# Batch 0's first eight heads scored in float32 from head-masked Q, and the loads of the first steps reordered

## The diff under test

Heads 0 to 7 of batch 0 are no longer scored from the stacks. ScalarE writes eight copies of Q, each with the rows of all other heads set to zero (scale and bias come from sums over the identity matrix), and TensorE takes each against the whole float32 K, over 128 rows. Only heads 8 to 15 of batch 0 go through DRAM, and all of it is issued by the one queue. Mask bias 0 moves ahead of x's turn. Three bias pieces are loaded ahead of the stacks, x 1 ahead of the second; x 2 and 3, the rows and the experts' table follow the stacks, and x 4 to 7, the second weights, the down and the up weights follow batch 1's bias. Batch 1's norm, projections and parts move into heads 1 to 5 of step 0; the expert products, with the table now in the hidden buffer, move behind head 11 of step 0, and the products with the up weights behind head 3 of step 1.

```diff
-    EARLY = 3 * QT
+    WHOLE = 8
...
-        expert_sb = PT[0:A + 1, :, :, :].rearrange("p n t s -> p (n t s)")[:, 0:expert.shape[1]]
+        expert_sb = hid[0:A + 1, :, :].rearrange("p b s -> p (b s)")[:, 0:expert.shape[1]]
+        q_head = x3T
+        head_rows = sb("head_rows", [P, H])
+        head_scale = sb("head_scale", [P, H])
+        head_bias = sb("head_bias", [P, H])
...
+        def qk_exact(b):
+
+            return u[:, 0:2, :] if b == 0 else qkf
+
...
             load_bias(0, 0)
+            load_x(1)
             load_bias(0, 1)
-            for b in range(1, B):
-                load_x(b)
-            sp.dma_start(rows_sb[:, :, :], rows.rearrange("(o r) d -> o r d", o=1).to_broadcast([P, 3, D])
-                         ).then_inc(sm["rows_in"], 16)
-            sp.dma_start(expert_sb, expert).then_inc(sm["expert_in"], 16)
+            load_bias(0, 2)
...
                 for i in range(NPARTS):
                     sp.dma_start(kparts_dram[b % 2, :, i].rearrange("j d h s -> (d h) j s"),
                                  parts[:, 1, :, :]).then_inc(parts_out[1], 16)
-                if b >= 1:
-                    sp.wait_ge(sm["parts_ready"], 2 * b + 2)
-                    sp.dma_start(qparts_dram[b % 2].rearrange("i d h s -> (d h) i s"),
-                                 parts[:, 0, :, :]).then_inc(parts_out[0], 16)
+                sp.wait_ge(sm["parts_ready"], 2 * b + 2)
+                sp.dma_start(qparts_dram[b % 2].rearrange("i d h s -> (d h) i s"),
+                             parts[:, 0, :, :]).then_inc(parts_out[0], 16)
                 if b >= 2:
                     sp.wait_ge(sm["scores_done"], H * (b - 1))
+                h0 = WHOLE if b == 0 else 0
                 sp.wait_ge(parts_out[1], 16 * NPARTS * (b + 1))
-                h1 = G if b == 0 else H
-                sp.dma_start(kstack[0:KROWS, b % 2, 0:h1, :].rearrange("p h s -> p (h s)"),
-                             kparts_dram[b % 2].rearrange("j i d h s -> (j i d) (h s)")[:, 0:h1 * S]
-                             ).then_inc(sm["first_in"] if b == 0 else k_in[b % 2], 16)
-                if b >= 1:
-                    sp.wait_ge(parts_out[0], 16 * (b + 1))
-                    for j in range(NPARTS):
-                        sp.dma_start(qstack[j * NPARTS * HD:(j + 1) * NPARTS * HD, b % 2, :, :]
-                                     .rearrange("p h s -> p (h s)"),
-                                     qparts_dram[b % 2].rearrange("i d h s -> (i d) (h s)")
-                                     ).then_inc(q_in[b % 2], 16)
+                sp.dma_start(kstack[0:KROWS, b % 2, h0:H, :].rearrange("p h s -> p (h s)"),
+                             kparts_dram[b % 2].rearrange("j i d h s -> (j i d) (h s)")[:, h0 * S:H * S]
+                             ).then_inc(k_in[b % 2], 16)
+                sp.wait_ge(parts_out[0], 16 * (b + 1))
+                for j in range(NPARTS):
+                    sp.dma_start(qstack[j * NPARTS * HD:(j + 1) * NPARTS * HD, b % 2, h0:H, :]
+                                 .rearrange("p h s -> p (h s)"),
+                                 qparts_dram[b % 2].rearrange("i d h s -> (i d) (h s)")[:, h0 * S:H * S]
+                                 ).then_inc(q_in[b % 2], 16)
                 if b == 0:
-                    sp.wait_ge(sm["first_in"], 16 * (NPARTS + 1))
-                    sp.dma_start(kstack[0:KROWS, 0, G:H, :].rearrange("p h s -> p (h s)"),
-                                 kparts_dram[0].rearrange("j i d h s -> (j i d) (h s)")[:, G * S:H * S]
-                                 ).then_inc(k_in[0], 16)
-                for g in range(2 if b == 0 else 1, NG):
+                    sp.dma_start(rows_sb[:, :, :], rows.rearrange("(o r) d -> o r d", o=1).to_broadcast([P, 3, D])
+                                 ).then_inc(sm["rows_in"], 16)
+                    load_x(2)
+                for g in range(3 if b == 0 else 1, NG):
                     load_bias(b, g)
                 if b == 0:
+                    load_x(3)
+                    sp.dma_start(expert_sb, expert).then_inc(sm["expert_in"], 16)
+                if b == 1:
+                    for i in range(4, B):
+                        load_x(i)
                     sp.dma_start(wts_sb[:, 6 * D:], wts[:, 6 * D:]).then_inc(sm["w2_in"], 16)
                     sp.dma_start(down_sb[:, 0:A], down).then_inc(sm["down_in"], 16)
                     sp.dma_start(up_sb[:, :], up).then_inc(sm["up_in"], 16)
...
-            rstd1_out(QT, EARLY)
-            rstd1_out(EARLY, B * QT)
-            adapter_ones()
+            rstd1_out(QT, 2 * QT)
+            drain = {(0, 3): [(qk_rest_out, 1)], (0, 4): [(qk_part3, 1, 1), (qk_part3, 1, 0)],
+                     (0, 10): [(rstd1_out, 2 * QT, 4 * QT)], (1, 10): [(hid_pads, 1)], (1, 12): [(rstd1_out, 4 * QT, B * QT)]}
             for n in range(-1, B):
                 for h in range(H):
                     c = item(n, 0)
@@ -419,8 +427,10 @@
                         mask_scores(c, h + AHEAD)
                     for f, back in table.get(h, []):
                         c = item(n, back)
-                        if c is not None and (back != -1 or c > 0):
...
-                    for dst in (qkf[:, w, :], parts[:, w, 0, :]):
+                    for dst in (qk_exact(b)[:, w, :], parts[:, w, 0, :]):
                         nc.scalar.activation(dst, src, ACT.Identity, bias=bias, scale=scale
                                              ).then_inc(sm["qk_ready"], 1)
...
+            def q_heads(b):
+
+                act.wait_ge(sm["head_set"], 3)
+                for h in range(WHOLE):
+                    nc.scalar.activation(q_head[:, h, :], q_bank(b)[:, 0:S], ACT.Identity, bias=head_bias[:, h:h + 1],
+                                         scale=head_scale[:, h:h + 1]).then_inc(sm["q_head_ready"], 1)
...
-            drain = {(-1, 10): [(first_q_stack, 0)],
-                     (0, 14): [(adapter_out, 0), (adapter_out, 1)],
+            drain = {(-1, 3): [(q_heads, 0)],
+                     (0, 2): [(x1T_out, 1)], (0, 3): [(qk_out, 1)],
+                     (1, 4): [(adapter_out, 0), (adapter_out, 1)],
...
+            mask_bias(0)
...
+            dve.wait_ge(sm["idf_in"], 16)
+            nc.vector.tensor_reduce(head_rows[:, :], idf[:, :].rearrange("p (d h) -> p h d", h=H),
+                                    mybir.AxisListType.X, ALU.add).then_inc(sm["head_set"], 1)
+            dve.wait_ge(sm["head_set"], 1)
+            dve.wait_ge(sm["qbias_set"], 1)
+            nc.vector.tensor_scalar(head_scale[:, :], head_rows[:, :], QS, None, ALU.mult).then_inc(sm["head_set"], 1)
+            nc.vector.tensor_scalar(head_bias[:, :], head_rows[:, :], qbias[:, 0:1], None, ALU.mult
+                                    ).then_inc(sm["head_set"], 1)
...
-            stats1(QT, EARLY)
-            stats1(EARLY, B * QT)
-            dve.wait_ge(sm["wsel_mm"], 1)
-            nc.vector.tensor_copy(wsel[0:A, :, 0:A].rearrange("o b a -> o a b"),
-                                  MC[0:A, 0:A * B].rearrange("o (a b) -> o a b", b=B)
-                                  ).then_inc(sm["wsel_ready"], 1)
-            nc.vector.tensor_copy(wsel[0:A, :, A], MC[0:A, A * B:A * B + B]).then_inc(sm["wsel_ready"], 1)
+            stats1(QT, 2 * QT)
+
...
-            drain = {(0, 15): [(halve_w2, 0)],
+            drain = {(0, 1): [(norm1, 1)], (0, 3): [(domains, 0)], (0, 5): [(qk_part2, 1)], (0, 7): [(v_out, 0)],
+                     (0, 9): [(stats1, 2 * QT, 4 * QT)], (0, 13): [(wsel_out, 0)],
+                     (1, 8): [(stats1, 4 * QT, 6 * QT)], (1, 10): [(stats1, 6 * QT, B * QT)],
+                     (1, 14): [(halve_w2, 0)],
...
-                        pe.wait_ge(sm["first_in"], 16 * (NPARTS + 1))
-                if h == (G if n == 0 else 0):
+                whole = n == 0 and h < WHOLE
+                if whole:
+                    pe.wait_ge(sm["q_head_ready"], h + 1)
+                    pe.wait_ge(sm["qk_ready"], 1)
...
+                    if whole:
+                        last = mm(bank[:, t * S:(t + 1) * S], q_head[:, h, t * P:(t + 1) * P], qk_exact(0)[:, 1, :],
+                                  start=not on_pe, stop=(not on_pe or t == QT - 1))
+                        continue
...
+            def expert_weights(n):
+
+                pe.wait_ge(sm["expert_in"], 16)
+                pe.wait_ge(sm["dom_ready"], 6)
+                pe.wait_ge(sm["ada_ready"], 2)
...
-            drain = {(0, 13): [(adapter_weights, 0), (adapter_weights, 1)],
+            drain = {(0, 2): [(turn_z1, 1)], (0, 3): [(project_qk, 1)], (0, 6): [(project_v, 0)],
+                     (0, 11): [(expert_weights, 0)],
+                     (1, 3): [(adapter_weights, 0), (adapter_weights, 1)],
```

(99 more changed lines are left out.)

## The program it belongs to

```python
emb = silu(sin_emb(timestep)) @ W_ada + b_ada
scale, shift = split(emb[:, None, :], 2)
x = ln(src) * (1 + scale) + shift                      # 8 x 256 x 128
q, k, v = (x @ Wq + bq), (x @ Wk + bk), (x @ Wv + bv)   # 16 heads of 8
scores = einsum('bhqd,bhkd->bhqk', q / sqrt(8), k) + attention_bias   # bias: 8 x 16 x 256 x 256
probs = softmax(where(src_mask, -inf, scores))
x = x + (einsum('bhqk,bhkd->bhqd', probs, v) @ Wo + bo)
x = x + (gelu2((ln(x) * g2 + beta2) @ W1 + b1) @ W2 + b2)
# adapter: A = 32, 16 experts, one chosen for each batch by its domain
hidden = gelu(x @ down_W.T + down_b)
hidden = hidden @ expert_W[d].T + expert_b[d] + domain_emb[d]
x = x + hidden @ up_W.T + up_b
out = ln(x) * ln_gamma + ln_beta
```

## The kernel as it stood

| | before |
|---|---|
| median of 3 runs | 267.44 us (262.36 to 269.38) |
| profiled execution | 264.47 us, span 262.7 us |
| TensorE busy | 224.4 us, 85% |
| VectorE busy | 205.4 us, 78% |
| ScalarE busy | 188.0 us, 72% |
| expert products (L1073) | 3.80 us, from 19.82 |
| one float32 product 128x256 (L926, at 61.29) | 0.60 us |
| a head's two bf16 products (L953, at 60.63) | 0.38 us |
| expert weights times up weights (L1086) | 1.93 us, from 49.94 |
| head 4 of step 1 begins (L950) | 62.71 us |

### Its profile

How to read it: one execution, slowest core, us unless ns; L and a number is a source line. 1 busy time by engine, 2 the same in 40 slices (tenths; PEclk the granted TensorE clock), 3 DMA queues, 4 the chain that set the end, 5 groups by cost and what they waited for, 6 DMA issues and landing times.

```text
span 262.7 us, 5939 instructions
## 1 busy us (share of the span) xinstructions
PE 224.4 (85%) x1867; PEld 173.0 (66%) x1896; DVE 205.4 (78%) x912; ACT 188.0 (72%) x408; POOL 84.0 (32%) x112
## 2 busy tenths in 40 slices
PE   0507459969988999999999999999999999998991
PEld 0306247756766777777777777787777768866871
DVE  3783528767998699869887988799879897964896
ACT  2420508758878987988798889878987877687580
POOL 3627205022603440362027112801280250010572
PEclk9999957979999999999999999999999999999998
DMA  4993998799589969977997799679977960000005
GB/s 127 327 262 81 220 329 268 170 303 332 151 178 303 335 186 214 348 228 204 214 335 236 192 240 343 211 183 246 341 220 181 297 204 0 2 2 2 0 17 143
DMA packets 55602, 53.68 MB, mean 204 GB/s; under 512 B 4546, under 2 KB 53987, under 8 KB 54564
## 3 DMA queue, kind: packets, MB, share of 16 engines
q1 hardware_dynamic: 54956, 52.53, 71.4%
q10 hardware_dynamic: 616, 0.79, 1.2%
HBM read 45.97 MB, written 7.34 MB: 203 GB/s over the span
## 4 chain that ended last, share of the span: by engine, by line
PE 58%; issue 15%; DVE 8%; DMA 6%; POOL 6%; SPq 5%; ACT 1%; DVEq 0%; POOLq 0%; ACTq 0%
PE bank L910 20%; PE bank L981 10%; PE bank L953 9%; PE bank L1034 6%; PE bank L950 4%; PE bank L1049 4%; SPq L216 3%; POOL F L339 3%; DMA qstack<-qparts_dram 3%; DMA x_sb<-in_x 2%; DMA qparts_dram<-parts 2%; DVE F L736 1%; PE bank L1059 1%; DVE x_sb L872 1%; POOL rstd L349 1%
## 5 line engine op out<-in xcount | busy, mean ns | idle before, releaser
L736 DVE CUSTOM_DVE_ANT_0 F<-bank,F 128x256 f32<-128x256 f32 x256 | 96.8, 419 | 36.0 <-PE bank L953 35.8
L504 ACT ACTIVATE PT<-bank 128x512 f32<-128x512 f32 x128 | 73.1, 589 | 23.2 <-PE bank L910 22.3
L910 PE MATMUL bank<-idf,F 128*128 128x128 f32 x512 | 79.1, 278 | 0.7 <-ACT PT L504 0.7
L910 PEld LDWEIGHTS bank<-idf,F 128*128 128x128 f32 x512 | 61.5, 144 | 4.5 <-issue 2.4
L514 ACT ACTIVATE F<-F,mx 128x256 f32<-128x256 f32 x128 | 57.8, 502 | 8.0 <-DVE mx L736 7.4
L953 PE MATMUL bank<-kstack,qstack 72*128 72x256 bf16 x256 | 51.2, 282 | 3.4 <-DMA kstack<-kparts_dram 1.5
L748 DVE TENSOR_SCALAR F<-F,mx 128x256 f32<-128x256 f32 x128 | 42.1, 371 | 0.0
L339 POOL TENSOR_TENSOR F<-F,maskb 128x512 f32<-128x512 f32 x32 | 37.2, 1172 | 3.2 <-DMA F<-in_fside 3.1
L953 PEld LDWEIGHTS bank<-kstack,qstack 72*128 72x128 bf16 x256 | 25.9, 102 | 16.2 <-issue 2.1
L950 PE MATMUL bank<-maskb,idb 128*128 128x512 bf16 x67 | 27.2, 406 | 10.0 <-DMA qstack<-qparts_dram 9.6
L347 POOL TENSOR_SCALAR rstd<-mv 128x2 f32<-128x2 f32 (+2 forms) x16 | 3.6, 226 | 100.4 <-DVE mv L792 88.0
(11 more groups left out here) (127 smaller groups left out, 309.0 us busy)
## 6 DMA issues: line engine op xcount, KB each, us to landing
F<-in_fside SPq DMA_DIRECT2D x32, 1024.0 KB, 11.8
kparts_dram<-parts SPq DMA_DIRECT2D x24, 192.0 KB, 2.5
kstack<-kparts_dram SPq DMA_DIRECT2D x7, 576.0 KB
qstack<-qparts_dram SPq DMA_DIRECT2D x21, 192.0 KB
qparts_dram<-parts SPq DMA_DIRECT2D x7, 192.0 KB, 3.0
x_sb<-in_x SPq DMA_DIRECT2D x8, 128.0 KB, 6.6
out<-x_sb SPq DMA_DIRECT2D x3, 256.0 KB, 2.3
mask_sb<-in_mask SPq DMA_DIRECT2D x8, 64.0 KB, 9.5
```

Of the source, the lines that this page charges most:

```text
L504: nc.scalar.activation(PT[:, k % NPT, :, :], ZB[k % 2][:, :].rearrange("p (t q) -> p t q", t=QT), ACT.Exp, scale=(-1.0 if center_engine(h) ...
L736: last = nc.vector.tensor_tensor_reduce(out=F[:, r, h % G, t, :], in0=SB[h % 2][:, t * S:(t + 1) * S], in1=F[:, r, h % G, t, :], scale=1.0 ...
L910: return mm(dst, src, idf[:, :], start=start, stop=stop, is_transpose=True)
```

## On the chip

The edit cost 1.4% of the run time.

The changed kernel takes 267.77 us (267.2 to 268.83, 4 runs) against 265.93 us of the kernel before; the ratio is 1.014, with a 95% interval of 1.0082 to 1.0198. It is 1.4% slower, where 262.5 us was forecast and a gain held to be likelier than a loss.

A forecast was written before the change was run, and what follows sets the result against it. TensorE bounds from about 85 us; in the first 60 it mostly waits for transfers. Of 5 to 7 us sooner, 3 survive, less a low clock: about 264 from 267.44, 261.5 from 264.47; taken 262.5 us, range 256 to 268.

The forecast's parts named there:

- step 1 be ready 5 to 7 us sooner: Start of step 1: the earlier first score and removed wait, less added TensorE and VectorE work, bring it some 5 to 7 us sooner.
- the adapter's up weights would land near 57: End of batch 1's load chain: last bias lands near 54, up weights near 57, with TensorE long waiting.
- head 4 of step 1 start near 59 to 60: Step 1 after 1.93 us of up-weight products: head 4 starts there against 62.71, 3 us gained.
- a low clock takes back part: TensorE after the wait for the up weights: a low clock takes back part of the 3 us; no separate size given.
- the first score would start near 14.0: Step 0: masked Q needs only ACT's copies, so the first score comes near 14.0 instead of 25.33, 11.3 us earlier.
- the wait in step 0 for the heads whose stacks come later: Step 0: TensorE's wait of 6.5 us that ends at 36.00 goes.
- The eight float32 heads: Step 0 on TensorE: 1.2 us per head against 0.38 in bf16, at most 6.6 us for eight heads.
- the expert products 3.79 (3.80 allowed): Step 0 on TensorE: the expert products, 3.80 us, now stand between heads.
- the up weights would come last and hold TensorE at head 3: Step 1, head 3: up weights come last on the one queue; 3 us gained of an expected 5 to 7.
- batch 1's K parts leave about 9 us sooner: The one queue: batch 1's K parts, issued at 41.19 before, can leave about 9 us sooner.
- The way to the other side that the forecast named: Up weights served only near 64, float32 heads plus pause leave a low clock into step 1: about 270 us; slower 0.10.

## Looking back

### Why the prediction was wrong, and what the change cost

The forecast was 262.5 us, a gain of some 3 us; measured were 267.77 us against 265.93, a loss of 1.4%. It let step 1 be ready 5 to 7 us sooner, let 3 us of this survive because the adapter's up weights would land near 57 and head 4 of step 1 start near 59 to 60 instead of 62.71, and said of what follows only that a low clock takes back part.

The main cause: the change puts the products with the up weights behind head 3 of step 1, and loads these weights at the very end of a long chain on the one queue. TensorE takes its work in the order of the program: it stands 3.35 us in front of these products (56.9 to 60.23) and runs nothing, with 12 heads of step 1 behind them. Head 4 begins at 62.69, where it began before (62.71), although step 1 had begun 7.3 us sooner. With the two small loads alone moved ahead the kernel took 259.49 us; with the loads left late and only the products moved from head 3 to head 7 it took 259.46. In this last kernel step 1 began as late as in the changed one (48.36 and 48.34), and step 2 began 7.6 us sooner (77.58 for 85.17). So the wait, with the half clock behind it, is worth 7 to 8 us, and without it the change is 1.2% (0.3 to 2.2) to 1.8% (0.9 to 2.6) faster than the kernel before.

Point by point:

- That the first score would start near 14.0 was right: 14.25, for 25.33 before. So was that the wait in step 0 for the heads whose stacks come later would go.
- That step 1 could be ready 5 to 7 us sooner was about right: its first score came 7.3 us sooner (48.34 for 55.68). Step 0's last score came near 42.4 instead of 52.9, about 10.5 us sooner, and TensorE then waited for the stacks. The eight float32 heads took 9.2 us of products (9.6 were allowed) and the expert products 3.79 (3.80 allowed). The expert products decide nothing: with them left out the kernel took 267.59 us, and the waits for the stacks and the up weights grew to 6.4 and 4.7 us.
- By head 4 these 7.3 us are gone: heads 0 to 3 with what stands between them took 8.54 us instead of 7.03, with a granted clock of 0.50 from 48.3 to 54.1; then come the wait of 3.35 us and the products, 2.5 us, which stood in step 0 before.
- That the up weights would come last and hold TensorE at head 3 was right, and named as what eats the gain. The landing was put too early, near 57; it was 60.2, and head 4 began at 62.69. The forecast let batch 1's K parts leave about 9 us sooner and moved the whole chain by that. They left 13.7 us sooner, but behind two bias pieces, and took 6.3 to 7.8 us each to land instead of 2.6 to 3.9; the stacks could be asked for only 7.3 us sooner. That the bias pieces are the reason is argued; no run moved them.
- The step that failed is the price of what comes behind that wait, "a low clock after the wait takes back part" of 3 us. From head 4 to step 2 it took 22.5 us instead of 18.3, 4.2 us more than before, and more than the 3 us that were to be gained. The granted clock is 0.50 from 62.7 to 68 and 0.57 from 78 to 82, where the kernel before had 1.00 from 60 on. At half clock about half of 5.3 us is lost, 2.6 us by estimate; the rest is the wait for the context (2.28 us against 0.86) and the low clock behind that. The late landing alone does not explain the loss: with the expert products left out the up weights were there at 56.72, as forecast, and still the products took 3.59 us instead of 1.93, the stretch behind head 4 again 22.5 us, and the kernel 267.59 us.
- The way to the other side that the forecast named, up weights near 64, a low clock into step 1 and about 270 us, is nearer to the time that was measured than the forecast is. Its landing missed the measured 60.2 by about as much as the likely 57 did, and the float32 heads, which it blamed in part, did not leave the clock low: it was at 1.00 from 18 to 33 us, where most of them ran.

A second suspicion came out in part. Some VectorE work of step 1 delays the context. With the up weights loaded early the stretch from head 4 to step 2 took 21.2 us; with VectorE's statistics for batches 4 to 7 moved as well 18.8, and with the clearing of the hidden buffer moved instead 19.8, of which 2.36 us were a wait for batch 2's stacks. But the medians were 258.77 and 258.86 us against 259.49, which can't be told from nothing, and with the statistics alone moved the kernel took 268.37. What stays open is why batch 1's stacks came between about 45.2 and 48.4 us in kernels that load them in the same order.

The Trainium skill, "DMA: Bandwidth & Descriptors", section "Queues, rings and completion order", says that each DMA engine consumes descriptors in ring order. The trace fits this, without testing it: the K parts behind two bias pieces took up to 7.8 us to land, and up to 3.9 us before the change.

### What to carry to other kernels

Work moved to the front is worth only what passes the next wait in the engine's order; follow the queue to the last load that an early product needs, and price that landing from issue to landing with what stands ahead of it. A small operand that one product needs belongs early in the queue, or the product belongs late in the engine's order: either was worth 7 to 8 us of 268 here. When a wait on TensorE is priced, price the half clock that can stand behind it too: here it cost about 2.6 us behind the wait of 3.35 us and 2.9 us behind the one of 5.32 (estimates, half of the stretches at 0.50). Not every wait brought it: with the up weights loaded early TensorE waited 2.02 us for the stacks, and the clock was 1.00 from 46 to 53 us.

### What was not expected of the hardware

The clock also fell without a pause. In the changed kernel TensorE ran the expert products, 32 of 8 columns each, from 32.98 to 36.8, and was busy throughout; behind them the granted clock was 0.57 (us, busy time of TensorE, its weight loads, VectorE, ScalarE and GpSimd, then TensorE's clock, DMA share and GB/s):

```profile
33.00:37.00 4.00, 3.90 (x68) 3.92 (x70) 2.81 (x11) 3.19 (x7) 2.46 (x3) 1.00 0.94 284
37.00:41.00 4.00, 3.94 (x29) 2.58 (x28) 3.12 (x14) 1.20 (x2) 0.00 (x0) 0.57 0.35 97
```

With one product of 256 columns in their place (33.08) the clock stayed at full in the same stretch, until the wait for the stacks:

```profile
33.00:37.00 4.00, 3.83 (x39) 2.36 (x38) 4.00 (x20) 2.65 (x7) 2.46 (x3) 1.00 0.55 154
37.00:41.00 4.00, 1.71 (x13) 1.15 (x11) 3.84 (x19) 3.09 (x7) 0.60 (x2) 1.00 0.82 214
```

In all changed kernels that kept the 32 products the clock from 37 to 41 us was 0.50 to 0.60. The kernel before ran them from 19.82, after a long wait; the granted clock reads 1.00 behind them there, yet a head's two bf16 products took 0.63 us (at 26.78), as they do at half clock. That stays open. So here the lower level, 1.2 GHz, followed a run of very narrow products as elsewhere a wait, though the engine counts as busy. And a pair of VectorE subtractions took 3.63 us beside two GpSimd memsets of 1.8 us, 1.38 with these moved away and two of GpSimd's mask additions beside it, and 0.61 while GpSimd stood still.
